# A decoder layer on one core: skip weights, moments, roots, zeroing and the first context products placed elsewhere in the queues

**Profile.** One profiled execution on the slowest core, in us unless ns is written; L12 is line 12 of the kernel. 1 busy time (PEld: TensorE's weight loads), 2 busy tenths in 40 slices (PEclk: granted clock), 3 DMA queues, 4 the chain that ended last, 5 costly groups with the idle time before them and its releaser, 6 DMA issues.

```text
span 256.9 us, 5599 instructions
## 1 busy us (share of the span) xinstructions
PE 234.9 (91%) x2112; PEld 193.5 (75%) x2112; DVE 190.6 (74%) x475; ACT 125.7 (49%) x297; POOL 140.1 (55%) x209
## 2 busy tenths in 40 slices
PE   7688994999899989999599999999999999999991
PEld 2565774767677776678599979888788788999991
DVE  3477669587878695679599755899999975777644
ACT  1266574486667758462465295533394413111100
POOL 3456467194847658765987896032225673444211
PEclk9799999799999999999989999999999999999997
DMA  6995000000000004470000000000000000000011
GB/s 173 386 350 146 4 3 3 0 3 3 0 3 3 4 0 163 168 247 0 3 0 1 3 0 4 1 0 0 3 0 1 0 3 0 20 23 21 20 33 51
DMA packets 9210, 11.84 MB, mean 46 GB/s; under 512 B 864, under 2 KB 8032, under 8 KB 9184
## 3 DMA queue, kind: packets, MB, share of 16 engines
q1 hardware_dynamic: 8896, 11.21, 13.1%
q10 hardware_dynamic: 288, 0.27, 0.6%
HBM read 10.43 MB, written 1.05 MB: 45 GB/s over the span
## 4 chain that ended last, share of the span: by engine, by line
PE 69%; DVE 13%; POOL 7%; issue 5%; ACT 3%; DMA 1%; POOLq 0%; DVEq 0%; ACTq 0%
PE ps L1210 10%; PE ps L1211 10%; PE ps L1209 10%; PE ps L1346 8%; PE ps L1419 7%; PE ps L1219 6%; PE ps L1312 3%; PE ps L1333 3%; PE ps L1296 2%; DVE negmax L901 2%; POOL pT L441 2%; PE ps L1442 2%; PE ps L1489 1%; PE ps L1551 1%; ACT xnT L586 1%
## 5 line engine op out<-in xcount | busy, mean ns | idle before, releaser
L441 POOL TENSOR_SCALAR_AFFINE_SELECT pT<-pT 128x512 f32<-128x512 f32 x32 | 23.0, 743 | 27.5 <-ACT pT L630 27.5
L1346 PE MATMUL ps<-kv,toep 128*128 128x288 f32 x96 | 30.8, 430 | 2.7 <-issue 2.5
L553 POOL TENSOR_TENSOR hT_lo<-gs,hT_hi 128x512 fp32r<-128x512 f32 x9 | 12.2, 1352 | 30.4 <-ACT hT_hi L783 30.4
L643 ACT COPY Y<-ps 128x320 f32<-128x320 f32 x32 | 14.4, 449 | 15.9 <-PE ps L1346 15.8
L1346 PEld LDWEIGHTS ps<-kv,toep 128*128 128x128 f32 x96 | 16.2, 190 | 7.6 <-issue 5.1
L901 DVE TENSOR_REDUCE negmax<-ps 128x4 bf16<-128x512 f32 x32 | 19.8, 679 | 2.8 <-PE ps L1268 2.8
L630 ACT ACTIVATE pT<-ps 128x512 f32<-128x512 f32 x32 | 17.3, 601 | 5.5 <-PE ps L1296 5.5
L778 ACT ACTIVATE gs<-ps 128x512 f32<-128x512 f32 x16 | 9.6, 599 | 19.6 <-PE ps L1211 19.6
L833 ACT CAST cT_hi<-ps 128x512 fp32r<-128x512 f32 x8 | 4.7, 587 | 27.8 <-PE ps L1551 27.8
L548 POOL TENSOR_TENSOR rstd<-var,power 128x1 f32<-128x1 f32 x8 | 4.4, 549 | 25.4 <-DVE var L1163 25.4
L1209 PE MATMUL ps<-down_hi,hT_lo 128*128 128x256 f32 x64 | 18.1, 283 | 0.0
(11 more groups left out here) (217 smaller groups left out, 740.8 us busy)
## 6 DMA issues: line engine op xcount, KB each, us to landing
toep<-in_L_xattn_ssm_kernel SPq DMA_DIRECT2D x4, 512.0 KB, 9.4
kk<-in_ctx SPq DMA_DIRECT2D x1, 1152.0 KB, 9.7
gate_sb<-in_L_ffn_gate_w SPq DMA_DIRECT2D x1, 1024.0 KB, 5.1
up_sb<-in_L_ffn_up_w SPq DMA_DIRECT2D x1, 1024.0 KB, 8.3
down_sb<-in_L_ffn_down_w SPq DMA_DIRECT2D x1, 1024.0 KB, 5.6
out<-y_out SPq DMA_DIRECT2D x8, 128.0 KB, 1.7
x_sb<-in_x SPq DMA_DIRECT2D x1, 768.0 KB, 11.1
deT<-in_L_ffn_down_embed SPq DMA_DIRECT2D x1, 512.0 KB, 6.7
```

Source lines behind the costliest of these rows:

```text
L441: nc.gpsimd.affine_select(out=pT[:, r, :, :, :].rearrange("p t e q -> p (t e) q"), in_=pT[:, r, :, :, :].rearrange("p t e q -> p (t e) q") ...
L553: nc.gpsimd.tensor_tensor(hT_lo[:, m, 512 * g:512 * (g + 1)], gs[:, u % 3, :], hT_hi[:, m, 512 * g:512 * (g + 1)], ALU.subtract).then_inc( ...
L643: nc.scalar.copy(Y[:, c, h, :, :, WR:YW].rearrange("p b d i -> p (b d) i"), conv_ps.rearrange("p (b i) -> p b i", i=HD)).then_inc(s["Y_rea ...
L1346: last = M(conv_ps.rearrange("p (b n) -> p b n", n=NPR)[:, :, 0:NU], toep[:, h, d * P:(d + 1) * P], kv[:, h // 2 % 2, k, h % 2, :, :, :].r ...
```

**Old kernel.**

| what | us |
|---|---|
| time, median of three runs | 257.69 |
| profiled execution: its own time | 258.63 |
| profiled execution: span | 256.9 |
| busy in the span: PE / DVE / POOL / ACT | 234.9 / 190.6 / 140.1 / 125.7 |

**Task.**

```python
# 1: attention, 16 heads of 16, causal
Xn = (X - mu) * rsqrt(var + EPS) * ln_g + ln_b
A  = softmax(where(causal, Q @ K.T / 4, -inf)); x = _layernorm(x + (A @ V) @ Wo + bo)
# 2: cross block, 16 heads of 8 positions, k = v = context, q = x
kv  = einsum("bhil,bhjl->bijhl", k, v)              # products within a head
y   = irfft(rfft(kv) * rfft(ssm_kernel))[..., :L]   # a causal convolution along l
out = y + kv * D                                    # D: the skip weight of each head
x   = _layernorm(x + einsum("bijhl,bhil->bjhl", out, q))
# 3: gated MLP 256 -> 1024 -> 256 plus 8 of 512 product-key experts
x   = _layernorm(x + silu(x @ gate_w) * (x @ up_w) @ down_w + experts)
```

**Change tried.** VectorE: `skip_weights` of heads 4 to 15 stands ahead of `q_cols` in its batch, not at the batch's end; the moments of batches 4 to 7 are taken two by two in the attention batches 1 and 2, not all four at the end of batch 1. GpSimd: it makes the context products of batch 0 (with a semaphore of their own); the root of batches 2 and 3 stands behind the masks of batch 0; `qm` is zeroed in two halves around the end of attention; in the cross block the roots of batches 0 and 1, the pair sums and the weight splits 0 to 3 have another order. ScalarE: `values_out(0)` ahead of `norm_cols(2)`, `wide_high(1)` directly behind `wide_high(0)`. TensorE: 15 warming matmuls for 12 and two more behind the first transpose; `x_transpose(2)` behind `values(0, 3)`.

```diff
--- before.py
+++ after.py
@@ -52,7 +52,7 @@
     G = 2
     TG = NT // G
     LOWEST = -3.0e38
-    WARM = 12
+    WARM = 15
     RANKS_AT = 10
     TG4 = H // 4
 
@@ -260,7 +260,7 @@
 
         names += "residual2_ready var2_ready rstd2_ready x1_ready".split()
 
-        names += "toep_ready kv_ready conv_in_psum Y_ready Y_wrapped".split()
+        names += "toep_ready kv0_ready kv_ready conv_in_psum Y_ready Y_wrapped".split()
 
         names += ("x1T_in_psum queries_ready terms_ready terms_paired sum_in_psum var3_ready rstd3_ready x2_ready "
                   "x2T_in_psum x2T_ready x2T_lo_ready").split()
@@ -433,6 +433,13 @@
                     ym = Y[:, c, 2 * b:2 * b + 2, :, ND - 1, WR:YW].rearrange("p h b i -> p (h b) i")
                     nc.gpsimd.tensor_copy(ym[:, :, HD // 2:HD], ym[:, :, 0:HD // 2]).then_inc(s["Y_wrapped"], 1)
 
+            pool.wait_ge(s["loaded_ctx0"], 16)
+            for c in range(KC):
+                src = kk[:, c, 0:2, :, 0:HD]
+                nc.gpsimd.tensor_tensor(kv[:, 0, c, :, :, :, :].rearrange("p h b d i -> p (h b) d i"),
+                                        view(src, [[KW, 2 * B], [0, ND], [1, HD]]),
+                                        view(src, [[KW, 2 * B], [1, ND], [1, HD]]), ALU.mult
+                                        ).then_inc(s["kv0_ready"], 1)
             keys_queries_low(0)
             low(wv_lo[:, :, :], w_sb["v"][:, :, :], wv_hi[:, :, :], (s["wv_hi_ready"], 1), "wv_lo_ready")
             def select(b, r):
@@ -443,6 +450,11 @@
                                         compare_op=ALU.is_ge, fill=0.0, base=0, pattern=[[0, KC * 2], [1, P]],
                                         channel_multiplier=-1).then_inc(s["probs_ready"], 1)
 
+            def norm_rstd(i):
+                pool.wait_ge(s["var1_ready"], i + 1)
+                nc.gpsimd.tensor_tensor(rstd1[:, 2 * i:2 * i + 2], var1[:, 2 * i:2 * i + 2],
+                                        power[:, 2 * i:2 * i + 2], ALU.pow).then_inc(s["rstd1_ready"], 1)
+
             def x_bias(b):
                 nc.gpsimd.tensor_tensor(xb_sb[:, b, :], x_sb[:, b, :], bo_row[:, :], ALU.add
                                         ).then_inc(s["x_bias_ready"], 1)
@@ -450,16 +462,12 @@
             for b in range(B - 1):
                 if FIRST_SPLIT <= b + 1:
                     norm_low(b + 1)
-                if b == 0:
-                    pool.wait_ge(s["var1_ready"], 2)
-                    nc.gpsimd.tensor_tensor(rstd1[:, 2:4], var1[:, 2:4], power[:, 2:4], ALU.pow
-                                            ).then_inc(s["rstd1_ready"], 1)
-                if b == 2:
-                    pool.wait_ge(s["var1_ready"], 3)
-                    nc.gpsimd.tensor_tensor(rstd1[:, 4:B], var1[:, 4:B], power[:, 4:B], ALU.pow
-                                            ).then_inc(s["rstd1_ready"], 1)
+                if b >= 2 and 2 * b < B:
+                    norm_rstd(b)
                 for r in range(RG):
                     select(b, r)
+                if b == 0:
+                    norm_rstd(1)
                 if b >= 1:
                     attn_rstd(b - 1)
                     wrap_products(b - 1)
@@ -490,6 +498,9 @@
             wrap_products(B - 2)
             x_bias(B - 1)
             wrap_products(B - 1, (0,))
+            pool.wait_ge(s["x_bias_ready"], B)
+            pool.wait_ge(s["xhat_ready"], B)
+            nc.gpsimd.memset(qm[:, 0:B * P], 0.0).then_inc(s["route_queries_zeroed"], 1)
             pair_terms(0, 0)
             wrap_products(B - 1, (1,))
             attn_rstd(B - 2)
@@ -498,25 +509,34 @@
             pair_terms(0, 1)
             select(B - 1, 2)
             select(B - 1, 3)
+            nc.gpsimd.memset(qm[:, B * P:2 * B * P], 0.0).then_inc(s["route_queries_zeroed"], 1)
             pair_terms(1, 0)
             pair_terms(1, 1)
-            for b in range(B):
+
+            def cross_rstd(b):
                 pool.wait_ge(s["var3_ready"], b + 1)
                 nc.gpsimd.tensor_tensor(rstd3[:, :], var3[:, :], power[:, 0:1], ALU.pow).then_inc(s["rstd3_ready"], 1)
-                if b == 1:
-                    attn_rstd(B - 1)
+
+            cross_rstd(0)
+            wide_low(0)
+            pair_terms(2, 0)
+            wide_low(1)
+            pair_terms(2, 1)
+            cross_rstd(1)
+            attn_rstd(B - 1)
+            pair_terms(3, 0)
+            x2_low(0)
+            pair_terms(3, 1)
+            wide_low(2)
+            wide_low(3)
+            for b in range(2, B):
+                cross_rstd(b)
                 if b + 2 < B:
                     pair_terms(b + 2, 0)
-                if 1 <= b < B - 1:
+                if b < B - 1:
                     x2_low(b - 1)
                 if b + 2 < B:
                     pair_terms(b + 2, 1)
-                if b == 0:
-                    wide_low(0)
-                    wide_low(1)
-                    pool.wait_ge(s["x_bias_ready"], B)
-                    pool.wait_ge(s["xhat_ready"], B)
-                    nc.gpsimd.memset(qm[:, :], 0.0).then_inc(s["route_queries_zeroed"], 1)
                 if b < B - 1:
                     wide_low(b + 2)
             for b in (B - 2, B - 1):
@@ -665,8 +685,8 @@
             probs(0, 3)
             high_keys(1)
             high_queries(1)
+            values_out(0)
             norm_cols(2)
-            values_out(0)
             conv_out(1, 1)
             norm_high(2)
             for b in range(1, B - 1):
@@ -728,7 +748,7 @@
             def route_cols(b):
                 act.wait_ge(s["route_query_in_psum"], b + 1)
                 if b == 0:
-                    act.wait_ge(s["route_queries_zeroed"], 1)
+                    act.wait_ge(s["route_queries_zeroed"], 2)
 
                 cols = qm[:, 2 * P * b:2 * P * (b + 1)].rearrange("p (t e) -> p t e", e=2)
                 for e in range(2):
@@ -754,10 +774,10 @@
             values_out(B - 1)
             cross_query_rows(2)
             wide_high(0)
+            wide_high(1)
             act.wait_ge(s["avT_in_psum"], B)
             nc.scalar.copy(avT[:, :, :], avT_ps).then_inc(s["avT_ready"], 1)
             cross_query_rows(3)
-            wide_high(1)
             x2_cols(0)
             wide_high(2)
             wide_high(3)
@@ -953,8 +973,6 @@
             dve.wait_ge(s["rstd1_ready"], 1)
             xhat(0)
             xhat(1)
-            dve.wait_ge(s["loaded_ctx0"], 16)
-            kv_products(0)
             dve.wait_ge(s["loaded_cols"], 16)
             q_cols(0)
             dve.wait_ge(s["identity_ready"], 2)
@@ -967,6 +985,8 @@
                     row_max(b, r)
                 if b >= 1:
                     attn_norm(b - 1)
+                if b % 2 == 1 and (b + 1) // 2 < TG4:
+                    skip_weights((b + 1) // 2)
                 q_cols(b + 1)
                 if b == 0:
                     dve.wait_ge(s["loaded_x1"], 16)
@@ -974,11 +994,12 @@
                 if b == 1:
                     dve.wait_ge(s["loaded_ctx1"], 16)
                 kv_products(b + 1, (0,))
+                if 1 <= b and 2 * b + 2 < B:
+                    variances(2 * b + 2, 2 * b + 4)
                 if b >= 1:
                     attn_res(b - 1)
                     if b + 2 < B:
-                        if b == 2:
-                            dve.wait_ge(s["rstd1_ready"], 3)
+                        dve.wait_ge(s["rstd1_ready"], (b + 2) // 2 + 1)
                         xhat(b + 2)
                 kv_products(b + 1, (1,))
                 v_rows(b + 1)
@@ -987,10 +1008,6 @@
                     xhat(2)
                 else:
                     attn_out(b - 1)
-                if b % 2 == 1 and (b + 1) // 2 < TG4:
-                    skip_weights((b + 1) // 2)
-                if b == 1:
-                    variances(4, B)
 
             def cross_products(b, c):
                 if c == 0:
@@ -1335,7 +1352,10 @@
 
             def conv(h, c):
 
-                pe.wait_ge(s["kv_ready"], KC * (h // 2 + 1))
+                if h < 2:
+                    pe.wait_ge(s["kv0_ready"], KC)
+                else:
+                    pe.wait_ge(s["kv_ready"], KC * (h // 2))
                 if h % 4 == 0:
                     pe.wait_ge(s["toep_ready"], h + 4)
                 i = KC * h + c
@@ -1357,6 +1377,7 @@
             keep_warm(WARM, 7)
             pe.wait_ge(s["identity_ready"], 1)
             x_transpose(0)
+            keep_warm(2, 7)
             project_keys(0)
             project_queries(0)
             project_values(0)
@@ -1375,9 +1396,9 @@
             values(0, 0)
             values(0, 1)
             scores(1)
-            x_transpose(2)
             values(0, 2)
             values(0, 3)
+            x_transpose(2)
             conv(1, 1)
             for b in range(1, B - 1):
                 values_transpose(b - 1)
```

**After the run.** Faster: a run takes 2.9% less time than it did.

The changed kernel takes 250.64 us in the median of four runs (249.32 to 251.13) against 257.41 us (257.03 to 258.65) of the kernel before in the same number of runs: ratio 0.9709, 95% interval 0.9668 to 0.975. The profiled execution had a span of 248.9 us and took 250.62 us, against 256.9 and 258.63 us before. Of all executions told of here one ran slow, a single one of 258.47 us in the fifth experiment, and it is left out where medians are compared.

What follows compares the result with a forecast made beforehand. TensorE was taken to set the time nearly everywhere. Terms 3.6 + 3.2 + 1.2 + 0.4 + 0.4 = 8.8 us gave a likeliest 249.3 us, range 246.0 to 253.5 us, with 0.91 for faster by over 1%.

Steps and rivals of the forecast that it cites:

- The cross block: GpSimd's root of cross batch 1 directly behind the pair sums removes x2's 2.9 us wait and 1.3 us slow clock: 3.6 us.
- The row maxima: Attention batch 2: moving skip weights and half the moments removes the 2.4 us wait, plus up to 1.7 us of clock: 3.2 us.
- the later skip weights: VectorE's skip weights in later attention batches: moving them gives 0.4 us, since TensorE idles only 1.8 us between 55 and 102 us.
- The start: First 16 projections, 3.58 us against 2.06 us at full clock: more warming matmuls give about 1.2 us of the 1.5 us.
- The root of attention batches 2 and 3 behind the masks of batch 0: GpSimd's order in the attention: placing this root behind those masks gives 0.4 us.
- GpSimd's products of batch 0: Context products of attention batch 0 on GpSimd, some 3 us there, should lie in its idle time.
- The strongest way to the other side: GpSimd's batch 0 products delay its key and query splits 3 us; roots behind masks and splits stall TensorE as before: 259 us.

Runs made afterwards that it cites:

- the fifth experiment: Changed kernel with both the later skip weights and the moments of batches 4 to 7 back at their batches' ends on VectorE: 256.65 us, ratio 0.9925 to before.

**Why the prediction was right or wrong.**

**The main cause.** The kernel went from 257.41 to 250.64 us because VectorE no longer does the skip weights and four moments at the end of an attention batch. There the skip weights held the next batch's first convolution, which reads the Toeplitz tiles that they change (three waits, 2.5 us in all), and the moments, with the skip weights ahead of them, held the row maxima of attention batch 2 (a wait of 3.0 us with both back, and a granted clock of 0.73 from 46 to 50 us behind it, 1.00 in the changed kernel). With these two moves alone undone the kernel took 256.20 us: 5.6 us slower, against the 6.8 us that the whole change gained by the medians. Undone one at a time they cost 1.4 us (skip weights) and 2.3 us (moments) by the medians, 2.1 and 2.5 us by the spans.

**Total: right, in part by luck.** 249.3 us were forecast with a range of 246.0 to 253.5 us, and faster; 250.64 us came. But it was right by two terms that missed in opposite directions: the cross block came about 3 us short, and VectorE's two moves in the attention gave about 2 us more than was counted. And the terms, 8.8 us in all, give 248.9 us from the median of 257.69 us before, not 249.3 us.

**The cross block, counted 3.6 us: wrong, this is the step that failed.** The forecast was that the inverse root of cross batch 1, placed directly behind the pair sums, removes a wait of 2.9 us and 1.3 us of slow clock. The old wait did go, but a new one of 1.7 us came one batch later, with the same slow clock (28 sums in 4.29 us; before 4.43 us). With this part alone undone the kernel took 251.25 us, so it is worth 0.6 us by the medians, not clear of noise, and 0.8 us by the spans. The two weight splits that were put off now stood in front of the root of batch 2. That was seen, and counted as 0.6 us. Not seen was ScalarE: its first split of the MLP's up weights waits for GpSimd's last split of the gate weights, and the copies of x2 stand behind it. With the root and the copies put ahead of the splits the kernel took 249.42 us, and still 1.4 us of waits were left in three smaller ones, for VectorE's normalised batch, ScalarE's copies and GpSimd's pair sums. What that run gained beyond the 0.3 us of idle time is the clock: 3.39 us for 28 sums.

**The row maxima, counted 3.2 us, and the later skip weights, counted 0.4 us: the mechanism of the first was right in the main, the terms too small.** The forecast was that VectorE would reach the row maxima of attention batch 2 in time with the skip weights and half of the moments out of the way. Together the two terms were 3.6 us; both moves undone cost 5.6 us (6.7 us by the spans). Of the two the moments made the wait: undone alone they brought 2.2 us of it back, the skip weights alone none. The later skip weights were mis-sized: the wait in front of three convolutions was 2.5 us in all, and it is put down to "issue" in the profile, as if nothing held it. The diff and the kernel told more than that word: the convolution of every fourth head waits for its Toeplitz tiles, and in the trace of before the one at 39.98 us started 0.09 us after the last skip weight ended:

```profile
38.21 1.68 DVE L933 SCALAR_TENSOR_TENSOR toep<-anti,row_sb,toep 128x128 f32<-128x128 f32 x4
...
39.98 0.72 PE L1346 MATMUL ps<-kv,toep 128*128 128x288 f32 x2 [0.84 <-issue]
```

The bound used instead, an idle time of 1.8 us between 55 and 102 us, left out the first of the three, at 40 us.

**The start, counted 1.2 us: right in the trace, not shown in the time.** More warming matmuls were to lift the clock of the first projections. The first 16 went from 3.58 to 2.06 us, and the values product started 1.57 us earlier. With the warming matmuls undone that start was 1.44 us later again, yet the time was 250.60 us, the same. In the profiled execution of that kernel the clock did not fall behind the cross block's wait, so the end stood at the same 248.9 us.

**The root of attention batches 2 and 3 behind the masks of batch 0, counted 0.4 us: wrong in sign by the trace, and in no run undone alone.** The lead of 1.57 us had shrunk to 1.32 us by the key projection of batch 2. The first mask was earlier (20.11 us, before 22.59 us), but the root, which had ended at 22.59 us, now ended at 23.98 us, and the transpose of batch 2 waited 0.59 us for the normalised rows. And the masks now ran beside VectorE's context products: the four took 3.2 us, before 2.5 us.

**GpSimd's products of batch 0, said to lie in its idle time: right.** They took 2.46 us from 9.60 us, and were done at 12.06 us; the key split behind them waited for ScalarE's rounded keys until 12.82 us, so they held nothing. The strongest way to the other side, to 259 us, was that these products hold GpSimd's splits by 3 us and that roots behind masks and splits make TensorE wait as often as before. Of it only the second half came true, and in two places: 1.7 us in the cross block and 0.59 us at the transpose of batch 2.

**What to carry to other kernels.**

A wait that the profile puts down to "issue" is to be looked up in the code: the three here went when VectorE's skip weights were moved and came back, 2.5 us to the tenth, when they were put back, so each was a wait for VectorE's semaphore on the Toeplitz tiles. When work is moved from in front of one root to in front of the next, the wait moves too; ask of every queue that waits for the moved work, not only of the one it was moved in. And where TensorE's clock falls in some executions and not in others, compare runs by their granted clock, and run the changed kernel again beside the experiments, before a difference of 1 us is given to an edit.

**What the runs showed of the hardware.**

The same wait did not always cost the same. In the changed kernel 1.7 us of idle TensorE was followed by a granted clock of 0.68 between 122 and 126 us, which with full and half clock as the two levels (2.4 and 1.2 GHz) is half clock for 64% of the stretch; with the warming matmuls undone, the same 1.7 us was followed by 1.00. The times follow: the changed kernel took 250.62, 251.13 and 250.66 us at mean clocks of 0.988 to 0.990 and 249.32 us at 0.996, and with the root of batch 2 first all four runs took 249.36 to 249.60 us at 0.995. So most of that edit's gain is a clock that stayed up each time and not a shorter path: the changed kernel's best run is as fast. In the kernels that have the 1.7 us wait and both moves of VectorE (the changed kernel and the one with the warming matmuls undone) two of eight runs had so high a mean clock. The Trainium skill, "TensorE: Matmul & The Clock Gate", section "What's actually happening", says that the window in which activity is judged runs freely and is not started anew by the kernel. By that, the same wait may fall well or badly in it, and the runs agree with it but don't prove it.

VectorE and GpSimd slowed each other. In the changed kernel two context products of VectorE (two inputs from SBUF) and the masks of batch 0 of GpSimd overlap between 20 and 22 us; there the slower product took 1256 ns, where the median of all is 816 ns, and the slowest mask 1215 ns. Before, where all but the first 0.2 us of these masks lay apart from the products, they took 630 to 713 ns. It is no matter of batch 0 alone: in both kernels every attention batch from 1 to 5 has one product of 1252 to 1271 ns and one mask of 1214 to 1221 ns beside it, and the root of batches 2 and 3 took 1.21 us before, beside two products that kept their 816 to 818 ns, and 0.70 us in the changed kernel, away from them. In the changed kernel (shortest, median and longest in ns):

```profile
L896 DVE TENSOR_TENSOR kv<-kk x2: 817/1036/1256, 19.6 to 20.4; 128x640 f32<-128x640 f32 x2
L896 DVE TENSOR_TENSOR kv<-kk x14: 805/816/1258, 19.6 to 91.1; 128x640 f32<-128x640 f32 x14
L448 POOL TENSOR_SCALAR_AFFINE_SELECT pT<-pT x4: 633/739/1215, 20.1 to 22.7; 128x512 f32<-128x512 f32 x4
```

The Trainium skill, "GPSIMD Engine Reference", section "1. Specifications", says that GpSimd's way to SBUF is shared with VectorE and contended by VectorE instructions with two SBUF inputs; this trace agrees.
